# Column tiles of 64 in the projections and the FFN, and a reordered softmax tail, in a one-block vision transformer

## What was changed

K, Q and V no longer multiply 128 columns of `hT`, of which 56 were zero, but the 72 tokens, and each block of 128 weight columns (96 for V) becomes two matmuls, of 64 and 64 (64 and 32) columns. The FFN's layers use weight blocks of 64 (64 and 32) columns in place of four (three) blocks of 32. The softmax sums of both sets go to one tile, with one reciprocal and one multiplication for both. The fourth `values` product is issued ahead of both turns, and ScalarE's copy of the third goes ahead of its copy of the first turn.

```diff
-        hT = sb("hT", [KH, 2, P])
+        hT = sb("hT", [KH, 2, T])
...
             weighted(1)
+            weighted(2)
             act.wait_ge(pT_ps, 1)
             act.activation(pT[:, 0, :], PT_PS[0], ACT.Copy).then_inc(pT_ok[0], 1)
-            weighted(2)
             weighted(3)
...
-            dve.memset(hT[:, :, T:P], 0.0).then_inc(const_ok, 1)
...
-            def shares(t):
+            def total(t):
 
                 dve.wait_ge(ex_ok, t + 1)
-                step(dve.tensor_reduce(SUM_PS[t], grid(t), AX_X, ALU.add))
-                step(dve.reciprocal(SUM_PS[t], SUM_PS[t]))
-                step(dve.tensor_tensor(rl[:, t, :], SUM_PS[t],
-                                       lamf[:, t * HJ:(t + 1) * HJ, :].rearrange("n j a -> n (j a)"), ALU.mult))
+                return mark(dve.tensor_reduce(rl[:, t, :], grid(t), AX_X, ALU.add))
+
+            less_maximum(0, maximum(0))
+            less_maximum(1, maximum(1))
+            dve.wait_ge(lamf_ok, 1)
+            total(0)
+            dve.wait_ge(dve_step, total(1))
+            inverse = ps[:, 5, NS:NS + 2 * HJ * MAPS].rearrange("n (t q) -> n t q", t=2)
+            step(dve.reciprocal(inverse, rl[:, :, :]))
+            step(dve.tensor_tensor(rl[:, :, :], inverse,
+                                   lamf[:, :, :].rearrange("n (t j) a -> n t (j a)", t=2), ALU.mult))
+            for t in range(2):
                 dve.tensor_tensor(pm[:, t].rearrange("n a j k -> n j a k"),
...
-            less_maximum(0, maximum(0))
-            less_maximum(1, maximum(1))
-            dve.wait_ge(lamf_ok, 1)
-            shares(0)
-            shares(1)
...
             def strips(dst, c0, g):
                 for k in range(2):
                     pe.wait_ge(hT_ok[k], 1)
-                    last = pe.matmul(dst, wqkv[:, k, c0 + g * P:c0 + (g + 1) * P], hT[:, k, :], start=(k == 0),
-                                     stop=(k == 1))
+                    for j in (0, HALF):
+                        c = c0 + g * P + j
+                        last = pe.matmul(dst[j:j + HALF, 0:T], wqkv[:, k, c:c + HALF], hT[:, k, :], start=(k == 0),
+                                         stop=(k == 1), skip_group_check=True)
...
             def turned_values(t):
+                c0 = 4 * HID + t * KH
                 for k in range(2):
-                    c0 = 4 * HID + t * KH
-                    last = pe.matmul(VT_PS[t], wqkv[:, k, c0:c0 + KH], hT[:, k, :], start=(k == 0),
-                                     stop=(k == 1))
+                    for a, b in ((0, HALF), (HALF, KH)):
+                        last = pe.matmul(VT_PS[t][a:b, 0:T], wqkv[:, k, c0 + a:c0 + b], hT[:, k, :], start=(k == 0),
+                                         stop=(k == 1), skip_group_check=True)
...
             values(2)
+            values(3)
             turn_weights(0)
-            values(3)
             turn_weights(1)
...
-                    for j in range(STRIPS):
-                        c0 = m * P + j * STRIP
-                        last = pe.matmul(FC_PS[m][j * STRIP:(j + 1) * STRIP, :], w0[:, k, c0:c0 + STRIP], hT2[:, k, :],
+                    for j in (0, HALF):
+                        last = pe.matmul(FC_PS[m][j:j + HALF, :], w0[:, k, m * P + j:m * P + j + HALF], hT2[:, k, :],
                                          start=(k == 0), stop=(k == 1), skip_group_check=True)
...
-                    for j in range(KH // STRIP):
-                        c0 = k * KH + j * STRIP
-                        last = pe.matmul(FO_PS[k][j * STRIP:(j + 1) * STRIP, :], w1[:, m, c0:c0 + STRIP], gT[:, m, :],
+                    for a, b in ((0, HALF), (HALF, KH)):
+                        last = pe.matmul(FO_PS[k][a:b, :], w1[:, m, k * KH + a:k * KH + b], gT[:, m, :],
                                          start=False, stop=(m == MT - 1), skip_group_check=True)
```

More of the change, by code:

```diff
@@ L192, in build_program @@
         S_PS = [ps[:, 4, 0:NS], ps[:, 5, 0:NS]]
-        SUM_PS = [ps[:, 4, NS:NS + HJ * MAPS], ps[:, 5, NS:NS + HJ * MAPS]]
         PT_PS = [ps[0:JK, 4, 0:P], ps[0:JK, 5, 0:P]]
@@ L234, in build_program @@
         dve_step, act_step, pool_step = sem("dve_step"), sem("act_step"), sem("pool_step")
-        CONSTS = 6
+        CONSTS = 5
         block = ctx.enter_context(nc.Block())
```

## The computation

```python
y = layernorm(patches) ; y = y @ W_proj + b_proj ; h = layernorm(y)      # 4096 -> 192
x = layernorm(h)
q, k = x @ Wq, x @ Wk          # two maps of 12 heads each, head size 16
v = x @ Wv                     # 12 heads, shared by both maps
out = softmax(q0 k0 / 4) v - exp(lambda) * softmax(q1 k1 / 4) v
h = h + out @ Wo + bo
x = layernorm(h)
h = h + gelu(x @ (w_fc * C0).T + b0) @ (w_proj * C1).T + b1              # 192 -> 768 -> 192
```

## The kernel as it stood

| | us |
|---|---|
| time, median of 2 runs | 51.5 (51.08 to 51.93) |
| time of the profiled execution | 50.52 |
| its span, slowest core | 48.5 |
| spans of the other cores | 46.7 to 48.3 |
| TensorE busy with matmuls | 41.8 (86%) |
| VectorE busy | 23.8 (49%) |
| ScalarE busy | 16.6 (34%) |
| GpSimd busy | 16.3 (34%) |

### Its profile

The page is one execution under the profiler, slowest core; times in us unless marked ns, Lnnn a source line. Parts: engine busy times, 40 slices in busy tenths (PEclk is TensorE's granted clock), DMA queues, the critical chain, the costliest instruction groups (busy, mean ns, idle before and its releaser), DMA issues.

```text
span 48.5 us, 1309 instructions; the slowest of 8 cores (46.7 to 48.5 us)
## 1 busy us (share of the span) xinstructions
PE 41.8 (86%) x431; PEld 30.4 (63%) x431; DVE 23.8 (49%) x66; ACT 16.6 (34%) x50; POOL 16.3 (34%) x35
## 2 busy tenths in 40 slices
PE   0499999968929899999999999999999999999310
PEld 0233339709829599986554779977978555799200
DVE  0840960960876903877426617606877225163100
ACT  0720500500507600400006343282593507998010
POOL 2402831940000000083000063997799980000000
PEclk9999999999999999999999999999999999999999
DMA  0399799899998999999996210000000000000001
GB/s 0 26 273 316 142 201 296 202 311 324 314 333 231 308 331 258 261 211 227 233 216 193 104 53 8 0 7 0 14 0 0 0 0 0 0 14 0 0 0 46
DMA packets 3141, 6.61 MB, mean 136 GB/s; under 512 B 626, under 2 KB 1664, under 8 KB 3136
## 3 DMA queue, kind: packets, MB, share of 16 engines
q1 hardware_dynamic: 2752, 6.45, 49.1%
q10 hardware_dynamic: 384, 0.10, 1.7%
HBM read 6.49 MB, written 0.06 MB: 135 GB/s over the span
## 4 chain that ended last, share of the span: by engine, by line
PE 59%; DMA 25%; SPq 7%; issue 3%; ACT 0%; ACTq 0%
DMA wp<-w_patch 25%; PE ps L621 15%; PE ps L678 6%; PE ps L739 5%; PE ps L605 5%; PE ps L800 4%; PE ps L791 4%; SPq L243 4%; SPq L247 3%; PE ps L748 3%; PE ps L718 2%; PE ps L709 2%; PE ps L765 2%; PE ps L730 1%; PE ps L660 1%
## 5 line engine op out<-in xcount | busy, mean ns | idle before, releaser
L621 PE MATMUL ps<-wp,xg 128*98 128x192 f32 (+1 forms) x64 | 12.3, 337 | 1.6 <-DMA wp<-w_patch 1.6
L621 PEld LDWEIGHTS ps<-wp,xg 128*98 128x98 f32 (+1 forms) x64 | 9.9, 167 | 4.1 <-issue 3.9
L605 PE MATMUL ps<-zeros 128*128 128x512 bf16 x25 | 9.1, 501 | 1.9 <-DVE ones L464 1.9
L605 PEld LDWEIGHTS ps<-zeros 128*128 128x128 bf16 x25 | 2.9, 124 | 6.2 <-issue 5.4
L475 DVE TENSOR_TENSOR xg<-xx,first 128x576 f32<-128x576 f32 x4 | 3.2, 809 | 5.6 <-DMA xx<-x 5.6
L369 ACT ACTIVATE xx<-xx 128x576 f32<-128x576 f32 x3 | 2.1, 684 | 8.0 <-DMA xx<-x 8.0
L300 POOL TENSOR_TENSOR first<-first,co 128x6 f32<-128x6 f32 x1 | 0.2, 199 | 10.5 <-ACT co L383 10.5
L323 POOL TENSOR_TENSOR w<-w,co 96x384 f32<-96x384 f32 (+3 forms) x6 | 3.5, 613 | 0.0
L678 PE MATMUL ps<-hT,wqkv_sb 96*128 96x128 f32 x24 | 3.2, 281 | 0.1
L678 PEld LDWEIGHTS ps<-hT,wqkv_sb 96*128 96x128 f32 x24 | 2.8, 192 | 0.4 <-issue 0.4
L478 DVE TENSOR_TENSOR half<-xx 128x576 f32<-128x576 f32 x4 | 3.0, 755 | 0.1
(11 more groups left out here) (128 smaller groups left out, 62.9 us busy)
## 6 DMA issues: line engine op xcount, KB each, us to landing
wp<-w_patch SPq DMA_DIRECT2D x5, 384.0 KB, 10.7
xx<-x SPq DMA_DIRECT2D x4, 288.0 KB, 7.8
wp<-w_patch SPq DMA_DIRECT2D x6, 192.0 KB, 12.7
wqkv_sb<-wqkv SPq DMA_DIRECT2D x1, 720.0 KB, 15.6
w<-w_fc SPq DMA_DIRECT2D x1, 576.0 KB, 16.1
w<-w_out SPq DMA_DIRECT2D x1, 576.0 KB, 16.5
wo<-w_o SPq DMA_DIRECT2D x1, 144.0 KB, 13.4
out<-res SPq DMA_DIRECT2D x1, 54.0 KB, 1.6
```

The costliest lines, as they stand in the source:

```text
L605: pe.matmul(dst, zeros[:, 0:P], zeros[:, :], start=True, stop=True)
L621: last = pe.matmul(Y[0:rows_of, 0:HID], xg[:, k, 0:rows_of], wp[:, k, :], start=(k == 0), stop=(k == NK - 1), skip_group_check=True)
```

## Timing with the edit

The change makes the kernel slower. Over all runs the median goes from 51.7 us (10 runs, 50.92 to 53.07) to 55.34 us (11 runs, 54.24 to 56.15). The profiled execution took 54.97 us, its slowest core has a span of 52.9 us, and the granted TensorE clock is 1.00 on all cores but one (0.967).

What follows compares the result with a forecast made beforehand. From 28 us on, TensorE was taken to bound the kernel almost wholly. Projections 1.1, softmax 0.1, FFN 0.1 and issue gap 0.5 sum to 1.8 us off 51.5, giving 49.7 us, range 48.8 to 51.1.

Steps and rivals of the forecast that it cites:

- The step that failed: FFN layers: a set of weight blocks still costs 70 to 75 ns; first layer gives nothing, second 0.1 us.
- K and Q: K and Q projections: passes fall from 117 ns to about 75 ns if two 64-wide tiles run side by side.
- V: V projection: its passes counted among the 32 K, Q and V passes falling to about 75 ns, 1.3 us together.
- The softmax tail: Softmax and turns: one reciprocal and one small multiplication dropped, fourth product ahead of the turns; 0.1 us gained.
- the 0.5 us by which the second set was to come earlier: Softmax: second set's weights, ready at 37.67 us before, come some 0.5 us earlier relative to the exponentials.
- TensorE does not stay fed: Around the turns: the forecast claimed TensorE stays fed with the fourth product ahead of them; counted 0.1 us.
- The issue gap: Ahead of the last three passes: 0.74 us gap, perhaps instruction fetch, falls behind the end; 0.5 us, two chances in three.
- The way to slower: 64-wide tiles don't overlap: about 160 passes at 70 ns cost 11.2 us for 7.8, ending near 54.5 us; slower 0.07.

## Review

### Why the prediction was wrong

**Main cause.** In the second FFN layer the change puts weight blocks of 64 and 32 columns next to each other, and its 48 passes take 6.13 us where the layer took 2.69 us. The same edit made alone in the kernel before takes it from 51.51 to 55.09 us. In the changed kernel with both blocks 64 wide the 48 passes take 1.68 us and the kernel 50.01 us; with the blocks of 64 and 32 kept but all 64-wide ones issued first, 3.26 us and 52.77 us. So it is neither width by itself but the alternation: neighbours don't run side by side, 1.6 us, and the 22 changes of width that the alternating order has more than the grouped one cost 0.13 us each, 2.9 us. The trace shows these changes one by one: a pass ends 63 ns after the one before it in the same block, and 180 or 207 ns after it where the width changes. The Trainium skill, page "TensorEngine Tiling (Array Packing)", section "Key Properties", states: "Changing tiling mode (not just tile) drains the TensorE". The trace agrees with that rule: it gives 128 ns a pass with alternating widths, 68 ns grouped, 35 ns with one width.

**The step that failed** was the sentence that in the FFN a set still costs 70 to 75 ns. A set is the passes of neighbouring weight blocks that were to run side by side. The prediction took the price of four equal blocks of 32, 1.39/20 = 70 ns in the first layer before, and applied it to every set of two blocks. That holds for 64 beside 64: the first layer after needs 1.40 us for 40 passes, 70 ns a set, as predicted. For 64 beside 32 a set takes 6.13/24 = 255 ns. The 96 output rows don't divide into blocks of 64, and the prediction didn't ask what the remaining 32 do to their neighbours. Predicted for the second layer: 0.1 us gained; measured: 3.44 us lost, although the 2.69 us before contain 0.74 us in which TensorE stood idle and that are gone after.

**K and Q: right.** Predicted were 75 ns in place of 117 ns for each full-width K and Q pass, if two 64-wide blocks over the 72 tokens run side by side. Forty of these 64-wide passes take 1.45 us, 72 ns a pair. K, Q and the three small products between them went from 3.57 to 2.69 us.

**V: the same step, a second time.** V was counted among the passes that fall to 75 ns, a gain of some 0.3 us. Its blocks are 64 and 32, and its two products went from 0.44 + 0.61 to 0.84 + 1.02 us, a loss of 0.8 us that eats what K and Q had saved: from the first K pass to the last score the kernel needs 5.61 us before and 5.60 us after. With V and the second layer both in blocks of 32 and the rest of the change kept, each V product takes 0.38 us, that stretch 4.60 us, and the whole kernel 49.55 us, 0.961 of before (0.951 to 0.970).

**The softmax tail: predicted 0.1 us gained, measured 0.1 us lost.** From the last score to the end of the turned weights times values it was 5.84 us and is 5.95 us. The shared reciprocal and multiplication make the first set wait for the second: its weights are ready 3.16 us after the last score (37.84 - 34.68), where it was 2.41 us (36.26 - 33.85), as this line of before shows:

```profile
35.88 0.38 DVE L571 TENSOR_TENSOR pm<-ps,rl 128x216 f32<-128x216 f32 x1
```

The second set's weights come after 3.44 us (38.12 - 34.68), where it was 3.82 us (37.67 - 33.85). So 0.38 us of the 0.5 us by which the second set was to come earlier is there. But TensorE does not stay fed, as the prediction had it: it stands idle for 0.20 us ahead of the two turns (L751), which now run back to back, and for 0.27 us ahead of the turned weights times the values (L768). The timeline of TensorE in the changed kernel shows this idle time and who ended it, at the end of each row:

```profile
37.98 1.09 PE L751 MATMUL ps<-ident,pm 128*108 128x128 f32 x8 [0.20 <-DVE pm L577]
39.35 0.52 PE L768 MATMUL ps<-vw,pT 108*18 108x193 f32 x8 [0.27 <-ACT pT L427]
```

No run undid this part alone; it is read from the two traces, so its cause is argued and not shown.

**The issue gap: went, as given two chances in three.** Before, TensorE stands idle for 0.74 us ahead of the last three passes of the second layer, 0.46 to 1.01 us on the other cores, and waits for nothing that the profile shows. This gap is in none of the kernels with 391 to 423 passes; the kernel before has 431. With the second layer put back to the very blocks of before, in the changed kernel, it takes 1.72 us with no gap, so the gap doesn't belong to that layer's blocks. That it is a fetch of instructions stays an assumption; no run brought it back.

**The way to slower** was named with a time of 54.5 us, close to the 55.34 us measured, but by luck, as its reason was another one: that 64-wide blocks don't overlap. They do, wherever these kernels put two of them side by side: 35 to 36 ns a pass. The prediction gave slower by over 2% a chance of 0.07, and the way that it named had blocks of equal width alone. The trace of before held a hint that it passed over: a V product took 0.44 us after the full-width K and Q products and 0.61 us after the scores, whose weight blocks have 18 columns, and the 0.17 us of difference lies in its first pass, which ends 280 ns after the last score pass where the next ones take 109 or 110 ns.

### What to carry to other kernels

Cut a weight matrix into blocks of one width within a stretch of matmuls; where the rest doesn't fit, narrower equal blocks or a padded last block were cheaper here than one odd block: 1.72 us and 1.68 us against 6.13 us for the second layer. If two widths can't be avoided, issue all of one and then all of the other: 3.26 us here. A TensorE row that is busy all the time and has "(+1 forms)" deserves a division of its time by its count, beside a row of one form.

### What the runs showed of the hardware

The prediction had no term for this: a change of width costs a time of its own beyond the lost overlap, 0.13 us each in the second layer, and it shows as busy time, not as idle time: the page gives 0.0 us idle ahead of the 6.13 us. The two V products of the changed kernel show the same steps, 179 to 180 and 207 to 208 ns from the end of one pass to the next at a change of width, 62 or 63 ns within a block. A like cost shows at other borders: the small product between K and Q, two passes of full width, takes 0.37 us behind 64-wide blocks in the changed kernel and 0.22 us behind full-width ones before. A pass over 72 columns costs the same with 64 and with 32 weight columns when nothing runs beside it: with the blocks grouped by width, the 24 passes of either width took 1.6 us, so here the narrower block saved nothing by itself.
